# A quantised MLP in f16: rounding by writes at an offset of 1024, other pair maxima, and the last chunk's values kept in PSUM

**Profile.** The page is one execution under the profiler, slowest core; times in us unless marked ns, Lnnn a source line. Parts: engine busy times, 40 slices in busy tenths (PEclk is TensorE's granted clock), DMA queues, the critical chain, the costliest instruction groups (busy, mean ns, idle before and its releaser), DMA issues. The chain is left out here.

```text
span 1229.5 us, 27616 instructions
## 1 busy us (share of the span) xinstructions
PE 1124.0 (91%) x9938; PEld 852.6 (69%) x9938; DVE 847.7 (69%) x2615; ACT 587.8 (48%) x1065; POOL 626.3 (51%) x662
## 2 busy tenths in 40 slices
PE   1699999999687889999979999999999999999995
PEld 0245454444433558787869888889999989898985
DVE  6899999998688972347645785547656666565653
ACT  1488887877664632235148333324333333343431
POOL 4788777877276949996000027731333323232323
PEclk9999999999799998999979999999999999999998
DMA  9778778877302017530469043338899899988884
GB/s 273 144 166 162 184 166 162 153 165 235 106 34 69 1 48 241 191 137 1 138 174 221 1 151 127 131 127 266 269 271 270 270 265 274 274 270 259 263 263 92
DMA packets 180760, 215.69 MB, mean 175 GB/s; under 512 B 91936, under 2 KB 163488, under 8 KB 168112
## 3 DMA queue, kind: packets, MB, share of 16 engines
q1 hardware_dynamic: 163552, 193.75, 54.5%
q0 software_dynamic: 13296, 16.92, 7.1%
q10 hardware_dynamic: 3808, 3.67, 0.9%
HBM read 143.86 MB, written 50.38 MB: 158 GB/s over the span
## 5 line engine op out<-in xcount | busy, mean ns | idle before, releaser
L2133 PE MATMUL banks<-moe_w,moe_hT 128*128 128x256 f16 x2472 | 278.7, 273 | 0.0
L2133 PEld LDWEIGHTS banks<-moe_w,moe_hT 128*128 128x128 f16 x2472 | 241.6, 98 | 27.9
L2044 ACT ACTIVATE moe_hf<-banks,moe_b 128x256 f32<-128x256 f32 (+1 forms) x440 | 178.5, 457 | 167.7 <-PE banks L2120 166.7
L1988 POOL DMA_INDIRECT out_x<-moe_y,slot_owner x71 | 114.8, 1617 | 260.6 <-DMA out_x<-moe_y,slot_owner 187.7
L758 DVE CUSTOM_DVE_ANT_0 masked<-banks,mask_bias 128x256 f32<-128x256 f32 x512 | 185.9, 419 | 21.6 <-PE banks L580 17.7
L2120 PE MATMUL banks<-moe_rT,moe_w 128*128 128x256 f16 (+1 forms) x1872 | 192.8, 263 | 0.0
L2120 PEld LDWEIGHTS banks<-moe_rT,moe_w 128*128 128x128 f16 x1872 | 169.6, 98 | 17.1
L490 ACT ACTIVATE probsT<-banks 128x1024 f32<-128x1024 f32 x128 | 130.7, 1021 | 49.2 <-PE banks L611 49.2
L2240 DVE TENSOR_TENSOR moe_hT<-moe_hf,moe_hT 128x512 f16<-128x512 f32 (+1 forms) x220 | 145.2, 660 | 7.6
L580 PE MATMUL banks<-kT,qT 48*128 48x256 f16 x512 | 92.1, 286 | 41.6 <-DMA qT<-q_split 21.8
L1974 POOL DMA_INDIRECT slots_x<-moe_xn,pos x64 | 64.8, 1013 | 118.6 <-DVE pos L2318 99.4
(11 more groups left out here) (341 smaller groups left out, 1812.4 us busy)
## 6 DMA issues: line engine op xcount, KB each, us to landing
moe_w<-moe_halves SPq DMA_DIRECT2D x80, 1024.0 KB, 5.2
moe_halves<-half_parts SPq DMA_DIRECT2D x18, 1024.0 KB, 6.3
slots_x<-empty_row SPq DMA_DIRECT2D x1, 9230.0 KB, 45.3
moe_rows<-slots_x SPq DMA_DIRECT2D x32, 260.0 KB, 6.1
half_rows<-in_L_ffn_Wfc SPq DMA_DIRECT2D x8, 1024.0 KB, 8.5
half_rows<-in_L_ffn_Wproj SPq DMA_DIRECT2D x8, 1024.0 KB, 7.9
moe_b<-in_L_ffn_bproj SPq DMA_DIRECT2D x39, 128.0 KB, 6.3
ctx_rows<-in_ctx SPq DMA_DIRECT2D x16, 256.0 KB, 3.2
```

Source lines behind the costliest of these rows:

```text
L1988: pool.indirect_dma_start(out=out_rows, out_offset=bass.IndirectOffsetOnAxis(ap=owner[:, s, t:t + 1], axis=0), in_=y[s % 2][:, t, :], in_o ...
L2044: ins = act.activation(hf[p][:, j, 0:width], src, ACT.Gelu_apprx_tanh, bias=b1[buffer][:, j:j + 1], scale=1.0 / WSCALE)
L2133: ins = pe.matmul(OUT[p][:, t * D:(t + 1) * D], hT[p][:, x, j, t * P:(t + 1) * P], w2[buffer][:, w, j, :], start=(j == 0 and (w, x) == PAR ...
```

**Starting point.**

| what | us |
|---|---|
| median of three runs (1231.92, 1233.59, 1239.23) | 1233.59 |
| span of the profiled execution (the profile gives no other time for it) | 1229.5 |
| first instruction of this stage | 326.0 |
| input scales ready (x_shift written) | 332.9 |
| first maximum on VectorE starts | 341.7 |
| last maximum ends | 380.6 |
| hidden scales ready (bq1q written) | 383.9 |
| first matmul of the second layer | 391.6 |
| last output added to X | 453.6 |
| VectorE busy in 400 to 440 | 39.3 |
| TensorE busy in 400 to 440 | 34.0 |
| GpSimd busy in 400 to 440 | 36.0 |

**Task.**

```python
def quant_act_uint8(x):
    s = max(max(x), EPS) / 255
    return clip(round(x / s), 0, 255) * s, s
def quant_linear(x, w, b):            # wq: int8 per output channel
    xq, s_in = quant_act_uint8(x)
    bq = round(b / (s_in * s_w)) * (s_in * s_w)
    return xq @ wq.T + bq
h = relu(quant_linear(layernorm(x), w1, b1))
x = x + quant_linear(h, w2, b2)
```

**Change tried.** The integers are written as f16. Scaled values get an offset of 1024, at which an f16 has no fraction, so that the write itself rounds; the offset is taken off later, together with the clipping at zero. The first chunk is rounded by VectorE, of each other chunk two tiles by ScalarE and two by GpSimd; ScalarE copies all weights first, and then the first turned chunk before it rounds another. In pass one, for 13 of the 32 pairs (every second one from the fourth to the twenty-eighth) TensorE computes b and a - b, for halves a and b of the chunk, with a difference of the inputs from GpSimd (x_step); ScalarE clips a - b at zero, and VectorE adds this to b and takes the maximum in the same instruction. The last chunk's four pairs stay in PSUM (one is computed again in place) and are the first that pass two scales and rounds; the other seven chunks follow. The hidden values go through f16 on their way. The diff, cut to its core (longer runs of removed lines are left out, since they stand in the listing above):

```diff
...
     TPC = 4
     NC = NT // TPC
     CW = TPC * P
+    HALF_CW = CW // 2
     PAIRS = J // 2
+    STEP = 1024.0
+    BY_ACT = 2
+    ORDER = [NC - 1] + list(range(NC - 1))
...
-        xu = [sb(f"xu{i}", [P, TPC, D]) for i in range(2)]
-        xq = [sb(f"xq{i}", [P, TPC, D], BF16) for i in range(2)]
-        xqT = sb("xqT", [P, KC, NT * P], BF16)
+        xu = [sb(f"xu{i}", [P, TPC, D], F16) for i in range(2)]
+        xqT = sb("xqT", [P, KC, NT * P], F16)
...
-        w1T = sb("w1T", [P, KC, FF], BF16)
-        w2T = sb("w2T", [P, J, D], BF16)
+        w1T = sb("w1T", [P, KC, FF], F16)
+        w2T = sb("w2T", [P, J, D], F16)
         ident_bf = sb("ident_bf", [P, P], BF16)
+        ident_h = sb("ident_h", [P, P], F16)
...
+        minus_step = sb("minus_step", [P, 1])
...
+        excess = [sb(f"excess{i}", [P, 2, HALF_CW]) for i in range(2)]
+        larger = [sb(f"larger{i}", [P, HALF_CW]) for i in range(4)]
+        x_step = [sb(f"x_step{i}", [P, KC, HALF_CW], F16) for i in range(2)]
...
-        hf = [sb(f"hf{i}", [P, 2, CW]) for i in range(2)]
-        hq = [sb(f"hq{i}", [P, J, CW], BF16) for i in range(2)]
+        kept = sb("kept_hidden", [P, J, CW], F16)
+        hf = [sb(f"hf{i}", [P, 2, CW], F16) for i in range(2)]
+        hq = [sb(f"hq{i}", [P, J, CW], F16) for i in range(2)]
         y = sb("y", [P, TPC, D])
...
-        TURN = banks[3].bitcast(BF16)
-        HID = (banks[0], banks[1], banks[3])
+        TURN = banks[3].bitcast(F16)
+        HID = (banks[1], banks[0], banks[3])
+        def max_bank(n):
+            return banks[3] if n == NC * PAIRS - 1 else banks[n % 2]
+        SPLIT = [n for n in range((NC - 1) * PAIRS) if n % 2 == 1 and n > 1]
+        KEPT = {1: HID[0], 2: HID[1], 3: HID[2], 0: banks[2]}
+        assert max_bank(NC * PAIRS - 3) is KEPT[1] and max_bank(NC * PAIRS - 2) is KEPT[2]
...
             pool.tensor_copy(ident_bf[:], ident[:]).then_inc(m_set, 1)
             pool.memset(ones[:], 1.0).then_inc(m_set, 1)
-            first = PIECES * CUT_BESIDE_ATTENTION
-            pool.wait_ge(m_q, 1)
-            for c in range(1, NC):
-                pool.wait_ge(m_u, c + 1)
+            pool.tensor_copy(ident_h[:], ident[:]).then_inc(m_set, 1)
+            pool.memset(minus_step[:], -STEP).then_inc(m_set, 1)
+            first, done = PIECES * CUT_BESIDE_ATTENTION, 0
+            pool.wait_ge(m_ab, 1)
+            def rounded(c):
                 if c >= 2:
                     pool.wait_ge(m_t, c - 1)
...
+                for t in range(BY_ACT, TPC):
+                    T = TPC * c + t
+                    ins = pool.tensor_scalar(xu[c % 2][:, t, :], X[:, T, :], x_scale[:, T:T + 1], x_shift[:, T:T + 1], ALU.mult, ALU.add)
+                ins.then_inc(m_up, 1)
+            def step(c):
+                pool.wait_ge(m_c, c + 1)
+                if c >= 2:
+                    pool.wait_ge(m_f, PAIRS * (c - 1))
+                at = c * CW
+                pool.tensor_tensor(x_step[c % 2][:], xqT[:, :, at:at + HALF_CW], xqT[:, :, at + HALF_CW:at + CW], ALU.subtract).then_inc(m_d, 1)
+            rounded(1)
+            step(0)
+            for c in range(1, NC - 1):
+                rounded(c + 1)
+                step(c)
+            for _ in range(PIECES * CUT_BESIDE_MLP - NC // 2):
+                cut_piece(pool, g.cut, first + done)
+                done += 1
+            pool.wait_ge(m_sh, 3)
+            for i in range(NC):
+                for half in range(2):
+                    at = TPC * ORDER[i] + 2 * half
+                    pair = X[:, at:at + 2, :]
+                    pool.tensor_tensor(pair, pair, bias_out[:].rearrange("p (t c) -> p t c", t=1).to_broadcast([P, 2, D]), ALU.add).then_inc(m_xb, 1)
+                if i % 2 == 1:
+                    cut_piece(pool, g.cut, first + done)
+                    done += 1
+            assert done == PIECES * CUT_BESIDE_MLP
...
-            def scaled(c):
-                i = c % 2
+            def rounded(c):
                 if c >= 2:
-                    act.wait_ge(m_q, c - 1)
-                for t in range(TPC):
+                    act.wait_ge(m_t, c - 1)
+                for t in range(BY_ACT):
                     T = TPC * c + t
-                    ins = act.activation(xu[i][:, t, :], X[:, T, :], ACT.Relu, bias=x_shift[:, T:T + 1], scale=x_scale[:, T:T + 1])
-                ins.then_inc(m_u, 1)
+                    ins = act.activation(xu[c % 2][:, t, :], X[:, T, :], ACT.Identity, bias=x_shift[:, T:T + 1], scale=x_scale[:, T:T + 1])
+                ins.then_inc(m_ua, 1)
             def columns(c):
                 i = c % 2
                 act.wait_ge(m_t, c + 1)
                 src = TURN[:, i * 1024:i * 1024 + 1024].rearrange("p (k t) -> p k t", k=KC)
-                act.activation(xqT[:, :, c * CW:(c + 1) * CW], src, ACT.Copy).then_inc(m_c, 1)
-            copy_weights(0)
-            copy_weights(1)
+                act.activation(xqT[:, :, c * CW:(c + 1) * CW], src, ACT.Relu, bias=minus_step[:, 0:1], scale=1.0).then_inc(m_c, 1)
+            def take_excess(n):
+                k = SPLIT.index(n)
+                act.wait_ge(m_f, n + 1)
+                if k >= 2:
+                    act.wait_ge(m_m, SPLIT[k - 2] + 1)
+                act.activation(excess[k % 2][:], max_bank(n).rearrange("p (q t) -> p q t", q=2)[:, :, HALF_CW:CW], ACT.Relu).then_inc(m_hc, 1)
+            for k in range(4):
+                copy_weights(k)
+            act.wait_ge(m_set, 4)
+            columns(0)
             act.wait_ge(m_ab, 1)
-            scaled(0)
-            copy_weights(2)
-            copy_weights(3)
-            scaled(1)
+            rounded(1)
             for c in range(NC):
-                columns(c)
+                if c * PAIRS + 1 in SPLIT:
+                    take_excess(c * PAIRS + 1)
+                if c + 1 < NC:
+                    columns(c + 1)
                 if c + 2 < NC:
...
+                    rounded(c + 2)
+                if c * PAIRS + 3 in SPLIT:
+                    take_excess(c * PAIRS + 3)
+            act.wait_ge(m_sh, 2)
+            for jp in (1, 3):
                 for q in range(2):
                     j = 2 * jp + q
-                    ins = act.activation(hf[n % 2][:, q, :], HID[n % 3][:, q * CW:(q + 1) * CW], ACT.Relu,
+                    ins = act.activation(kept[:, j, :], KEPT[jp][:, q * CW:(q + 1) * CW], ACT.Identity,
                                          bias=bq1q[:, j:j + 1], scale=scale1q[:, j:j + 1])
                 ins.then_inc(m_h, 1)
+            for r in range((NC - 1) * PAIRS):
+                jp = r % PAIRS
+                act.wait_ge(m_f2, r + 1)
+                if r >= 2:
+                    act.wait_ge(m_hq, PAIRS + r - 1)
+                for q in range(2):
+                    j = 2 * jp + q
+                    ins = act.activation(hf[r % 2][:, q, :], HID[r % 3][:, q * CW:(q + 1) * CW], ACT.Identity,
+                                         bias=bq1q[:, j:j + 1], scale=scale1q[:, j:j + 1])
+                ins.then_inc(m_h, 1)
...
             def columns(c):
                 i = c % 2
-                pe.wait_ge(m_q, c + 1)
+                if c == 0:
+                    pe.wait_ge(m_uv, 1)
+                else:
+                    pe.wait_ge(m_ua, c)
+                    pe.wait_ge(m_up, c)
                 if c >= 2:
                     pe.wait_ge(m_c, c - 1)
                 for t in range(TPC):
                     for k in range(KC):
                         at = i * 1024 + k * CW + t * P
-                        ins = pe.transpose(TURN[:, at:at + P], xq[i][:, t, k * P:(k + 1) * P], ident_bf[:])
+                        ins = pe.transpose(TURN[:, at:at + P], xu[i][:, t, k * P:(k + 1) * P], ident_h[:])
                 ins.then_inc(m_t, 1)
+            def first_half(dst, c, j):
+                for k in range(KC):
+                    ins = pe.matmul(dst, w1T[:, k, j * P:(j + 1) * P], xqT[:, k, c * CW:(c + 1) * CW], start=(k == 0), stop=(k == KC - 1))
+                return ins
             def first_linear(dst, c, jp, done):
                 for q in range(2):
-                    j = 2 * jp + q
-                    for k in range(KC):
-                        ins = pe.matmul(dst[:, q * CW:(q + 1) * CW], w1T[:, k, j * P:(j + 1) * P],
-                                        xqT[:, k, c * CW:(c + 1) * CW], start=(k == 0), stop=(k == KC - 1))
+                    ins = first_half(dst[:, q * CW:(q + 1) * CW], c, 2 * jp + q)
                 ins.then_inc(done, 1)
             def for_max(c, jp):
                 n = c * PAIRS + jp
                 if n < 2:
                     pe.wait_ge(m_wc, 2 * (n + 1))
-                else:
+                elif n < NC * PAIRS - 1:
                     pe.wait_ge(m_m, n - 1)
-                first_linear(banks[n % 2], c, jp, m_f)
+                if n not in SPLIT:
+                    return first_linear(max_bank(n), c, jp, m_f)
+                pe.wait_ge(m_d, c + 1)
```

(155 more changed lines are left out.)

**Predicted.** VectorE was taken to bound pass one, and TensorE's 0.87 us per group plus VectorE's waiting to set pass two. Start 3.3, pass one -2, pass two 9: about 10.5 us gained, 1223 us, 80% between 1214 and 1231.

**After the run.** The kernel now needs 0.5% less time.

The changed kernel takes 1228.4 us where the kernel before takes 1233.6 us, a ratio of 0.995 with a 95% interval of 0.993 to 0.997. The gain is between 3.7 and 8.6 us, about half of the forecast's 10.5.

The account below looks back on a forecast made before the run.

Parts of the forecast that it names:

- The start: Start of the quantised MLP: VectorE rounds the first chunk, its copy goes ahead, first matmul 3.3 us earlier.
- Pass one: Pass one, bound by VectorE: 13 of 32 pairs reduced in two instructions; 2 us lost, not 5 won.
- the hoped-for saving of 13 shorter maxima: Pass one: two-operand instructions at about 0.8 us a pair against 1.20 would save some 5 us.
- a loop through one tile: Pass one: matmuls 1.04, clipping 0.6, VectorE 0.8, hand-overs 0.15 in series; 2.6 us for two pairs against 2.4.
- Pass two: Pass two: 57 us plus 3 to 4 us of waiting, where 69.7 us pass; gain about 9 us.
- The price of the waiting: Pass two: VectorE's roundings still wait beside GpSimd despite f16 input, priced at 3 to 4 us.
- The base: Pass two: sixty groups at 0.87 us, the wait at the start and the end make 57 us.
- The slower ending: Pass one's hand-over chain takes 6.5 us per chunk, not 4.8, costing 12 us; pass two gains only 6: 1237 us.

**Why the prediction was right in direction and too large in size.**

The kernel became faster, inside the stated range (1214 to 1231), but by 5.2 us and not by 10.5. The main cause of the measured outcome: pass two became 7.9 us shorter (69.8 to 61.9 us from the hidden scales to the last output), mostly because VectorE rounds from f16 values, and pass one gave 3.7 us of it back (38.9 to 42.6 us), because a pair whose maximum is taken in two steps holds its PSUM tile through three engines. Every part came out worse than forecast; by the stage's own marks the four misses, 0.7, 1.7, 1.1 and 1.1 us, make up the whole difference.

- **The start: forecast 3.3 us, measured 2.6.** The step held that VectorE would round the first chunk and ScalarE's copy would no longer stand behind a second scaling. That is so: the copy began 0.1 us after TensorE had turned the chunk, where it had begun 1.8 us after, and rounding took VectorE 1.70 us, where ScalarE's 2.07 and VectorE's 0.69 had followed each other. The forecast gave no working for its 3.3 us, so it can't be said which term was too large.
- **Pass one: forecast 2 us lost, measured 3.7.** The step replaced the hoped-for saving of 13 shorter maxima by a loop through one tile of 2.6 us for two pairs, against 2.4 before. The loop measured 2.65 to 2.66: matmuls 1.08, clipping 0.60, VectorE 0.77, and some 0.2 of hand-overs. The mechanism was right. The sum was rounded down: 13 times 0.2 is 2.6 and not 2. Measured, twelve full turns took 31.9 us where 24 whole reductions take 28.8, 3.1 lost; the first three pairs with the wait for the fourth took 5.26 us where they had taken 4.03, 1.2 lost; and behind the last split pair 0.6 was won. In the first pairs VectorE waited 0.78 and 0.39 us more than before; the granted clock of TensorE was 0.50 to 0.53 there (339 to 343 us), the lower of its two levels. Two runs show the cause of the loss in the turns. With whole reductions put back (the clipping and the differences of the inputs go with the split) and all else kept, pass one took 38.5 us and the kernel 1224.5 us (ratio to the kernel before 0.991). With the split kept and a third PSUM tile in turn, it took 35.0 us. So the split saves 3.5 us against whole reductions where a third tile hides its loop, and costs 4.1 us with two (3.3 in another profile of the same pass, whose first pairs had less of that wait).
- **The gap between the passes: not in the forecast, 1.1 us lost.** The chain from the last maximum to the hidden scales grew from 3.3 to 4.4 us, though it has one instruction less. In the changed kernel a multiplication of 128x128 took 1.07 us, and an addition of 128x8 before it 0.50, while GpSimd cut its last weight pieces; each ended within 0.1 us of the end of a GpSimd instruction. They cost 0.8 and 0.3 us more than before; the instruction left out gave back 0.2, and another 0.2 went around the matmul behind them, which ran at TensorE's lower clock (0.80 us for 0.38). With whole reductions put back GpSimd was idle by then, and the chain took 3.0 us. VectorE's rows of the changed kernel, with GpSimd's beside them:

```profile
382.93 0.61 POOL L144 CAST half_parts<-half_rows 128x512 f16<-128x512 f32 x1
383.06 0.50 DVE L1298 TENSOR_TENSOR hm<-hm,bq 128x8 f32<-128x8 f32 x1
383.60 0.16 DVE L1299 TENSOR_REDUCE h_part<-hm 128x1 f32<-128x8 f32 x1
383.63 1.15 POOL L146 TENSOR_TENSOR half_parts<-half_rows,half_parts 128x512 f16<-128x512 f32 x1
383.80 1.07 DVE L1300 TENSOR_SCALAR top_diag<-ident,h_part 128x128 f32<-128x128 f32 x1
```

   In the run with whole reductions, without GpSimd:

```profile
380.11 0.28 DVE L1297 TENSOR_SCALAR top_diag<-ident,h_part 128x128 f32<-128x128 f32 x1
```

   That GpSimd is the reason is not shown. In the kernel before, GpSimd was cutting in the same place, and there the two instructions were not longer:

```profile
379.75 1.49 POOL L151 TENSOR_SCALAR half_rows<-half_rows 128x512 f32<-128x512 f32 x1
...
381.11 0.17 DVE L1217 TENSOR_TENSOR hm<-hm,bq 128x8 f32<-128x8 f32 x1
381.30 0.61 POOL L153 CAST half_parts<-half_rows 128x512 f16<-128x512 f32 x1
...
381.69 0.30 DVE L1220 TENSOR_SCALAR top_diag<-ident,h_part 128x128 f32<-128x128 f32 x1
382.00 1.15 POOL L155 TENSOR_TENSOR half_parts<-half_rows,half_parts 128x512 f16<-128x512 f32 x1
```

   So if it is the overlap, it depends on which GpSimd instruction runs and when; no run took that work alone away.
- **Pass two: forecast 9 us, measured 7.9.** The step was 57 us at TensorE's pace of 0.87 us for a group, plus 3 to 4 us in which VectorE's roundings wait for GpSimd. The price of the waiting was about right: without GpSimd's bias adds pass two took 58.7 us for 61.9, so these adds go with 3.3. The base was too low by about 1.7 us. It counted sixty groups behind a start of 4.4 us, though two of them run within the start, and left 0.4 us for the end. Without the bias adds the start took 5.0 us, in which VectorE scaled two of the kept groups itself (3.1) and rounded all four (1.5); then 58 groups took 51.1, with one wait of 0.9 before the last four, and the end behind them 1.6. The first groups from the second layer's first matmul on ran at the lower level of TensorE's clock: without the adds two took 2.31 us in place of twice 0.87, in the changed kernel 2.80 (391.92 to 394.72). There the granted clock (PEclk) fell to 0.50, 1.2 GHz, while TensorE stood idle for 3.49 us before the matmul that spreads the largest hidden value, and it was back for the third group:

```profile
384.92 0.80 PE L1188 MATMUL banks<-top_diag,ones 128*128 128x128 f32 x2 [3.49 <-DVE top_diag L1300]
...
391.92 1.92 PE L1209 MATMUL banks<-w2T,hq 128*128 128x256 f16 x8
393.63 1.25 PE L1151 MATMUL banks<-xqT,w1T 128*128 128x512 f16 x4
394.72 1.04 PE L1209 MATMUL banks<-w2T,hq 128*128 128x256 f16 x8
```

```profile
core 0: us, PE busy (x) PEld busy (x) DVE busy (x) ACT busy (x) POOL busy (x), PEclk, DMA share, GB/s
380.00:384.00 4.00, 1.43 (x7) 0.46 (x5) 3.83 (x8) 0.00 (x0) 3.76 (x5) 0.98 0.00 0
384.00:388.00 4.00, 1.83 (x4) 0.63 (x4) 2.75 (x8) 0.97 (x2) 0.78 (x1) 0.50 0.36 78
388.00:392.00 4.00, 3.47 (x9) 1.22 (x10) 3.90 (x9) 3.27 (x5) 0.00 (x0) 0.50 0.97 336
392.00:394.00 2.00, 2.00 (x10) 1.28 (x9) 1.90 (x6) 1.45 (x2) 0.37 (x1) 0.50 0.56 229
394.00:398.00 4.00, 4.00 (x28) 2.59 (x27) 2.81 (x2) 2.79 (x4) 4.00 (x4) 0.99 0.01 2
```

   The kernel before paid about the same in this place (granted clock 0.50 from 392 to 394 us, 3.03 us for its first two groups), so the clock explains part of the low base and nothing of the gain. What the forecast gave to the kept groups was mostly the f16 values' work: with those values f32 again, pass two took 67.8 us and the kernel 1238.4, a ratio of 1.001. So the f16 values are worth 5.8 us, and the kept groups with the other edits 2.0 beside f32 values; their worth beside f16 values was not measured.
- **The slower ending** (6.5 us for a chunk of pass one, the rounding unchanged beside GpSimd, 1237 us; its own terms add up to 1238) did not come: a chunk took 5.3 us.

On the wait for GpSimd: the Trainium skill, "SBUF — State Buffer", section "SBUF: two separate sides", says that VectorE, in its two-port modes or with two inputs from SBUF, and GpSimd share one pair of ports, which one instruction holds to its end while the other waits. The traces of pass two agree: 0.43 us alone, 1.45 beside GpSimd's adds of 1.50 us. Between the passes of the kernel before no such wait is seen: a multiplication of 128x128 took 0.30 us, though GpSimd's cast ran for 0.2 us beside it; the rows don't say why. The wait did not use up what the narrower input won, though: the mean of 28 roundings fell from 1.25 us with f32 input to 0.95 with f16, by as much as one alone (0.69 to 0.43).

**What to carry to other kernels.**

A cheaper instruction on the busiest engine saves nothing if the work around it makes a buffer's loop longer than that engine's work: add up matmul, each further engine and the hand-overs for one PSUM tile, divide by the number of tiles in turn, and compare that with the busiest engine's time for one pair. Here 2.66 us for two pairs in two tiles stood against 2.40 before, and a third tile turned a loss of 4.1 us into a gain of 3.5. Narrowing what VectorE reads paid 5.8 us here, where VectorE set the pace and shared its time with GpSimd. It is also worth asking how the engines' work falls around a short serial chain, and at which clock TensorE comes out of it.

**What the runs showed of the hardware that was not expected.**

- VectorE instructions of 128x8 and 128x128 elements took 0.50 and 1.07 us in the changed kernel beside GpSimd's cast and subtraction, and 0.17 and 0.28 with GpSimd idle. Beside GpSimd's work in the kernel before they took 0.17 and 0.30, so overlap alone does not decide it; what does is open.
- In the short chain between the passes TensorE's granted clock fell to 0.50 and stayed there for some 10 us (384 to 394), well into pass two.
- ScalarE's clipping of 128x512 from PSUM took 0.60 us, its scaling of the same size with a scale and a bias from SBUF 0.77. The Trainium skill, "ScalarE: Activation LUTs", section "What ACT_TABLE_LOAD costs", gives about 93 ns for each such operand; the traces agree with 0.18 us for two, though the function and the output's type differ too.
- The attention ahead of the stage, the same in all kernels here, ended up to 5.5 us apart from profile to profile (x_shift at 332.0 to 337.5 us), as much as the change is worth.
